# A fused two-layer block: x4's tokens centred by the weights, its feature order made behind the up projection, attention from reciprocals to projection by pairs of tiles

## What was changed

Centring. Because a layer normalisation takes off the mean of every token, x4 may come without it. The residual product takes `centre` (identity less 1/128) in place of `ident`, and the projection takes `wp_c` and a bias row from `bp_c`, which are `wp_t` and the bias with the mean over the output features taken off. VectorE makes both ahead of the first expert gate (`projection_weights`); GpSimd's bias splitting waits for `bp_c`. With a mean of zero the row maxima, minima, their centring and the shifts go; one reduction of the absolute value per half takes their place (`row_sizes`), both behind both halves' statistics. `normalise_residual` scales only; ScalarE takes half 0 in two portions around x4's second copy, and two tiles of half 1; VectorE takes the other two, scale only.

Feature order of x4. It can't come from the centred x4. `xT` and `aoT` are kept (half 0's normalised transposes go to `y0`, `aoT` lies two buffers further), and behind the last up pass TensorE computes `ident` x `xT` + `wp_t` x `aoT` in banks 6 and 7, four fp32 products of 512 columns. ScalarE copies them with the bias as a column (`bp_t`, a new column of `pa`) behind `floor_o`. The eight x4 transposes, the two copies behind `nx` and TensorE's wait for them go.

Pairs. Reciprocal, numerators, q's division, add, transposes, copy and projection run by pairs of tiles, with a semaphore step each; the second pair's reciprocal stands ahead of the first pair's add. `keep_warm` counts change: 2 and 3 ahead of the projections become 3 and 3; the 3 ahead of each x4 transposition become 10 ahead of the normalised half 0; the banks move. ScalarE's table load for Sigmoid stands between the two halves' copies of `aoT`, no longer behind the copy of x4.

```diff
@@ -28,8 +28,8 @@
-PA = {"wq": 0, "wkT": 128, "wvT": 256, "ctxT": 384, "rwT": 640, "bq": 648, "bk": 649}
-PA_COLS = 650
+PA = {"wq": 0, "wkT": 128, "wvT": 256, "ctxT": 384, "rwT": 640, "bq": 648, "bk": 649, "bp": 650}
+PA_COLS = 651
@@ -178,7 +178,7 @@
-            aoT.append(hidden[:, (4 + h) * 512:(5 + h) * 512])
+            aoT.append(hidden[:, (6 + h) * 512:(7 + h) * 512])
@@ -234,11 +234,13 @@
-        bp_t = sb("bp_t", [1, D])
-        row_max = sb("row_max", [128, HALVES, TILES])
-        row_min = sb("row_min", [128, HALVES, TILES])
-        far = sb("far", [128, 2, HALVES * TILES])
-        sizes = sb("sizes", [128, 2, HALVES * TILES])
+        bp_t = sb("bp_t", [128, 1])
+        wp_c = sb("wp_c", [128, D])
+        bp_c = sb("bp_c", [1, D])
+        wp_stats, bp_stats = sb("wp_stats", [128, 6]), sb("bp_stats", [1, 6])
+        wp_mean, bp_mean = sb("wp_mean", [128, 2]), sb("bp_mean", [1, 2])
+        row_size = sb("row_size", [128, HALVES * TILES])
+        sizes = sb("sizes", [128, HALVES * TILES])
@@ -455,12 +460,10 @@
-            for k, name in ((1, "bp1"),):
-                pool.wait_ge(tg_ready, 1)
-                link(pool.tensor_tensor(bp_t[:, :], R(name), tg[0:1, G_XATTN1:G_XATTN1 + 1].broadcast_to([1, D]),
-                                        ALU.mult))
-                link(pool.tensor_tensor(row_hi[:, k, :], bp_t[:, :], ones[0:1, 0:128], ALU.mult))
-                pool.tensor_tensor(row_lo[:, k, :], bp_t[:, :], row_hi[:, k, :].bitcast(f32), ALU.subtract)
+            for k in (1,):
+                pool.wait_ge(bpc_ready, 1)
+                link(pool.tensor_tensor(row_hi[:, k, :], bp_c[:, :], ones[0:1, 0:128], ALU.mult))
+                pool.tensor_tensor(row_lo[:, k, :], bp_c[:, :], row_hi[:, k, :].bitcast(f32), ALU.subtract)
@@ -490,10 +493,11 @@
                 for t in range(TILES):
-                    last = pool.tensor_tensor(by_head(qn[h])[:, t * HEADS:(t + 1) * HEADS, :],
+                    scaled = pool.tensor_tensor(by_head(qn[h])[:, t * HEADS:(t + 1) * HEADS, :],
-                                              r[:, t, :].unsqueeze(2).broadcast_to([128, HEADS, HD]), ALU.mult)
-                last.then_inc(qn_ready, 1)
+                                                r[:, t, :].unsqueeze(2).broadcast_to([128, HEADS, HD]), ALU.mult)
+                    if t % TPB == TPB - 1:
+                        scaled.then_inc(qn_ready, 1)
@@ -633,6 +637,7 @@
+            act.activation(bp_t[:, :], A("bp", 1), ACT.Copy, scale=tg[:, G_XATTN1:G_XATTN1 + 1]).then_inc(wp_ready, 1)
@@ -644,28 +649,32 @@
-            def normalise_residual(h):
-                act.wait_ge(shift_ready, norms_to(6) + h + 1)
-                for t in range(TILES - h):
-                    last = act.activation(xn[:, h * TILES + t, :], x4[:, h * TILES + t, :], ACT.Identity,
-                                          bias=shift[:, h, t:t + 1], scale=rstd[:, h, t:t + 1])
+            def normalise_residual(h, which):
+                act.wait_ge(x4_ready, h + 1)
+                act.wait_ge(rstd_ready, 7 + h)
+                for t in which:
+                    last = act.activation(xn[:, h * TILES + t, :], x4[:, h * TILES + t, :], ACT.Copy,
+                                          scale=rstd[:, h, t:t + 1])
-            for h in range(HALVES):
-                evac(aoT[h], bank[4 + h][:, :], aoT_mm, h + 1, aoT_ready)
+            def attention_columns(h):
+                for k in range(BPH):
+                    evac(pair(aoT[h], k), pair(bank[4 + k], k), aoT_mm, h * BPH + k + 1, aoT_ready)
+            attention_columns(0)
+            act.activation(table_load[:, 0:1], row[0:1, 0:1], ACT.Sigmoid)
+            attention_columns(1)
-            act.activation(table_load[:, 0:1], row[0:1, 0:1], ACT.Sigmoid)
+            normalise_residual(0, range(0, 2))
-            for h in range(HALVES):
-                normalise_residual(h)
-            evac(half(xT, 0), bank[6][:, :], xT_mm, 5, xT_ready)
+            normalise_residual(0, range(2, TILES))
+            normalise_residual(1, range(0, 2))
+            evac(half(y0, 0), bank[6][:, :], xT_mm, 5, xT_ready)
-            for h in range(HALVES):
-                evac(half(x4T, h), bank[4 + h][:, :], x4T_mm, h + 1, x4T_ready)
@@ -723,6 +732,10 @@
+            act.wait_ge(wp_ready, 2)
+            for h in range(HALVES):
+                act.wait_ge(x4T_mm, h + 1)
+                act.activation(half(x4T, h), bank[6 + h][:, :], ACT.Identity, bias=bp_t[:, :]).then_inc(x4T_ready, 1)
@@ -1031,6 +1044,22 @@
+            def projection_weights():
+                dve.wait_ge(pb_in, 16)
+                dve.wait_ge(row_in, 16)
+                step(dve.bn_stats(wp_stats[:, :], B("wpT")))
+                n = step(dve.bn_stats(bp_stats[:, :], R("bp1")))
+                dve.wait_ge(dve_step, n)
+                step(dve.bn_aggr(wp_mean[:, :], wp_stats[:, :]))
+                n = step(dve.bn_aggr(bp_mean[:, :], bp_stats[:, :]))
+                dve.wait_ge(dve_step, n)
+                dve.tensor_scalar(wp_c[:, :], B("wpT"), wp_mean[:, 0:1], tg[:, G_XATTN1:G_XATTN1 + 1],
+                                  ALU.subtract, ALU.mult).then_inc(wpc_ready, 1)
+                dve.tensor_scalar(bp_c[:, :], R("bp1"), bp_mean[0:1, 0:1], tg[0:1, G_XATTN1:G_XATTN1 + 1],
+                                  ALU.subtract, ALU.mult).then_inc(bpc_ready, 1)
+            projection_weights()
@@ -1078,39 +1107,39 @@
-            def sums_inverted(h):
-                for k in range(BPH):
-                    dve.wait_ge(nd_mm, h * BPH + k + 1)
-                    dve.reciprocal(inv[h][:, k * TPB:(k + 1) * TPB, :, :].rearrange("p t k a -> p t (k a)"),
-                                   nd(h, k)[:, :, NUM:]).then_inc(inv_ready, 1)
-            def attention(h):
-                for t in range(TILES):
-                    k = t // TPB
-                    dve.wait_ge(inv_ready, h * BPH + k + 1)
+            def sums_inverted(h, k):
+                dve.wait_ge(nd_mm, h * BPH + k + 1)
+                dve.reciprocal(inv[h][:, k * TPB:(k + 1) * TPB, :, :].rearrange("p t k a -> p t (k a)"),
+                               nd(h, k)[:, :, NUM:]).then_inc(inv_ready, 1)
+            def attention(h, k):
+                dve.wait_ge(inv_ready, h * BPH + k + 1)
+                for t in range(k * TPB, (k + 1) * TPB):
-            def add_q(h, n):
+            def add_q(h, k, n):
-                dve.wait_ge(qn_ready, h + 1)
-                dve.tensor_tensor(ao[h], ao[h], qn[h][:, :], ALU.add).then_inc(ao_ready, 1)
-            def row_extreme(t, h, op):
+                dve.wait_ge(qn_ready, h * BPH + k + 1)
+                dve.tensor_tensor(pair(ao[h], k), pair(ao[h], k), pair(qn[h], k), ALU.add).then_inc(ao_ready, 1)
+            def attended(h):
+                sums_inverted(h, 0)
+                n = attention(h, 0)
+                sums_inverted(h, 1)
+                add_q(h, 0, n)
+                add_q(h, 1, attention(h, 1))
+            def row_sizes(h):
-                return step(dve.tensor_reduce(t[:, h, :], tiles(x4, h), X, op))
-            def extremes_centred(h, n, m):
-                dve.wait_ge(dve_step, n)
-                step(dve.tensor_tensor(far[:, 0, h * TILES:(h + 1) * TILES], row_max[:, h, :], mv[:, h, :, 0], ALU.subtract))
-                dve.wait_ge(dve_step, m)
-                return step(dve.tensor_tensor(far[:, 1, h * TILES:(h + 1) * TILES], mv[:, h, :, 0], row_min[:, h, :], ALU.subtract))
+                return step(dve.tensor_reduce(row_size[:, h * TILES:(h + 1) * TILES], tiles(x4, h), X, ALU.max,
+                                              apply_absolute_value=True))
@@ -1119,29 +1148,22 @@
-            sums_inverted(0)
-            add_q(0, attention(0))
-            sums_inverted(1)
-            add_q(1, attention(1))
-            residual_statistics(0)
-            n = row_extreme(row_max, 0, ALU.max)
-            residual_statistics(1)
-            shifts(7)
-            extremes_centred(0, n, row_extreme(row_min, 0, ALU.min))
-            n = row_extreme(row_max, 1, ALU.max)
-            m = row_extreme(row_min, 1, ALU.min)
-            shifts(8)
-            n = extremes_centred(1, n, m)
+            for h in range(HALVES):
+                attended(h)
+            for h in range(HALVES):
+                residual_statistics(h)
+            row_sizes(0)
+            n = row_sizes(1)
-            link(dve.tensor_tensor_reduce(sizes[:, :, :], far[:, :, :],
-                                          rstd[:, :, :].rearrange("p h t -> p (h t)").unsqueeze(1).broadcast_to([128, 2, HALVES * TILES]),
+            dve.wait_ge(rstd_ready, 8)
+            link(dve.tensor_tensor_reduce(sizes[:, :], row_size[:, :], rstd[:, :, :].rearrange("p h t -> p (h t)"),
-            t = TOKENS // D - 1
-            dve.tensor_scalar(xn[:, t, :], x4[:, t, :], mv[:, 1, TILES - 1, 0:1], rstd[:, 1, TILES - 1:TILES],
```

(55 more changed lines are left out.)

## What the kernel has to compute

```python
    x = x + jnp.tanh(g_xattn[0]) * _L0_xattn_ref(_layernorm(x, axis=-1), ctx_1024, ...)
    x = x + jnp.tanh(g_ffn[0]) * _L0_ffn_ref(_layernorm(x, axis=-1), ...)
    x = x + jnp.tanh(g_xattn[1]) * _L1_xattn_ref(_layernorm(x, axis=-1), ctx_1024, ...)
    x = x + jnp.tanh(g_ffn[1]) * _L1_ffn_ref(_layernorm(x, axis=-1), ...)
    # _L1_xattn_ref: q and k are softmaxed within each head of 8 features
        D_inv = 1.0 / jnp.sum(q * k_cumsum, axis=-1, keepdims=True)
        kv = jnp.einsum('bhnd,bhne->bhde', k, v)
        out = q + jnp.einsum('bhnd,bhde->bhne', q, kv) * D_inv
        return out @ Wp.T + bp
    # _L1_ffn_ref: act_qdq rounds to steps of max|x| / 32767 over the whole tensor
        x = act_qdq(x)
        up = act_qdq(x @ lpbq_dequant(w_up).T)
        gate = act_qdq(x @ lpbq_dequant(w_gate).T)
```

## Baseline

| | us |
|---|---|
| median of 3 runs (lowest to highest) | 137.42 (137.28 to 137.87) |
| profiled execution | 137.44 |
| its span (first to last instruction) | 135.6 |

### Its profile

How to read it: one execution, slowest core, us unless ns; L and a number is a source line. 1 busy time by engine, 2 the same in 40 slices (tenths; PEclk the granted TensorE clock), 3 DMA queues, 4 the chain that set the end, 5 groups by cost and what they waited for, 6 DMA issues and landing times.

```text
span 135.6 us, 1958 instructions
## 1 busy us (share of the span) xinstructions
PE 112.7 (83%) x590; PEld 81.7 (60%) x590; DVE 112.6 (83%) x329; ACT 82.5 (61%) x159; POOL 38.1 (28%) x59
## 2 busy tenths in 40 slices
PE   6999989999999999999999999785999400059990
PEld 4587767466565788877665768664778200036670
DVE  5798988799419999999949698879788998799872
ACT  3344294917755658787636124249888999970730
POOL 1017402230359920059400292633011030100000
PEclk9999999999999999999999999999999985556998
DMA  4998000000248722333000000000000000000004
GB/s 117 301 408 321 3 0 0 0 0 5 82 166 320 274 73 94 64 99 80 0 5 0 0 0 2 0 0 7 0 0 0 0 2 0 0 0 0 5 0 155
DMA packets 4413, 8.76 MB, mean 65 GB/s; under 512 B 417, under 2 KB 1825, under 8 KB 4146
## 3 DMA queue, kind: packets, MB, share of 16 engines
q1 hardware_dynamic: 4400, 8.62, 18.8%
q10 hardware_dynamic: 2, 0.00, 0.0%
HBM read 8.07 MB, written 0.56 MB: 64 GB/s over the span
## 4 chain that ended last, share of the span: by engine, by line
PE 55%; DVE 23%; issue 9%; ACT 6%; POOL 4%; DVEq 0%; POOLq 0%
PE bank L1472 8%; PE bank L1421 6%; PE bank L1423 5%; PE bank L1426 5%; PE bank L1452 4%; PE bank L1303 3%; DVE amax_u L1167 3%; DVE amax_g L1167 3%; PE bank L1329 3%; PE bank L1324 2%; PE bank L1323 2%; POOL q_soft L493 2%; PE bank L1657 2%; DVE hidden L1212 2%; DVE nx L1217 2%
## 5 line engine op out<-in xcount | busy, mean ns | idle before, releaser
L1303 PE MATMUL bank<-zero 128*128 128x256 f16 x112 | 18.3, 316 | 14.9 <-ACT ng L717 13.6
L573 ACT ACTIVATE hidden<-bank 128x512 f32<-128x512 f32 x32 | 18.4, 592 | 12.3 <-PE bank L1426 11.1
L1303 PEld LDWEIGHTS bank<-zero 128*128 128x128 f16 x112 | 12.3, 113 | 18.5 <-ACT ng L717 14.0
L1421 PE MATMUL bank<-xhi,we_hi 128*128 128x512 f32 x32 | 17.1, 533 | 0.0
L1005 DVE TENSOR_TENSOR hidden<-hidden,q_exp 128x512 f32<-128x512 f32 x12 | 10.1, 868 | 4.8 <-DMA q_exp<-gates 2.9
L420 POOL TENSOR_TENSOR rstd<-var,neg_half 128x4 f32<-128x4 f32 x7 | 7.1, 1015 | 20.5 <-DVE var L769 20.5
L1423 PE MATMUL bank<-xhi,we_lo 128*128 128x512 f32 x32 | 12.6, 394 | 0.0
L1426 PE MATMUL bank<-xlo,we_hi 128*128 128x512 f32 x32 | 12.0, 395 | 0.0
L1472 PE MATMUL bank<-hidden,wexp 128*128 128x512 f32 x24 | 11.9, 592 | 0.0
L433 POOL TENSOR_TENSOR we_lo<-wexp,we_hi 128x256 fp32r<-128x256 f32 (+1 forms) x8 | 8.0, 1007 | 11.8 <-DVE gate L940 8.6
L579 ACT ACTIVATE high_parts<-hidden 128x512 fp32r<-128x512 f32 x12 | 7.6, 634 | 4.4 <-DVE hidden L1005 4.3
(11 more groups left out here) (277 smaller groups left out, 293.8 us busy)
## 6 DMA issues: line engine op xcount, KB each, us to landing
wexp<-in_experts SPq DMA_DIRECT2D x2, 1024.0 KB, 8.2
q_exp<-gates SPq DMA_DIRECT2D x6, 256.0 KB, 3.2
q_soft<-gates SPq DMA_DIRECT2D x6, 256.0 KB, 3.3
wq<-in_lpbq SPq DMA_DIRECT2D x1, 576.0 KB, 10.2
stream<-in_x SPq DMA_DIRECT2D x2, 256.0 KB, 3.9
xn<-gates SPq DMA_DIRECT2D x1, 512.0 KB, 6.6
x<-gates SPq DMA_DIRECT2D x1, 512.0 KB, 7.3
pa<-in_packa SPq DMA_DIRECT2D x1, 325.0 KB, 3.1
```

The source lines that it names most:

```text
L573: act.activation(ge[p % NB][:, :], bank[4 + p % NB][:, :], ACT.Gelu).then_inc(gelu_done, 1)
L1303: mm(bank[b][:, 0:256], zero16[:, 0:128], zero16[:, 0:256], start=True, stop=True)
L1421: mm(out_, w_hi[e][:, k], half(xhi, h), start=True, stop=False)
```

## Measured

The kernel now needs 1.0% less time.

The changed kernel takes 136.09 us (median of 8 executions, 135.86 to 136.48), the kernel before 137.37 beside it on the same chip. The ratio is 0.990, 95% interval 0.988 to 0.992. The forecast was 135.9 us, the range 135.4 to 136.9. The profiled execution took 136.13 us with a span of 134.3; 1.83 lie around it, as before.

What follows compares the result with a forecast made beforehand. From 83 to 97 us a chain of short steps across engines was taken to bound the kernel, the rest moving with `mul_x`. Centring's cumulative gain of 1.54, other parts zero: 137.44 - 1.54 = 135.9 us, range 135.4 to 136.9.

Steps and rivals of the forecast that it cites:

- The sum's 1.54: Total gain forecast, all from `mul_x` ready at 95.68 us; taken from 137.44 us.
- Pairs: Attention stage by pairs of tiles: nothing won, last `ao` at 89.2 us as now, including 0.2 for engines sharing SBUF.
- The first rival: VectorE and GpSimd take turns at SBUF in the attention: 0.84 in full, last `ao` 0.64 later, 136.6 us; chance 0.14.
- Behind the last `ao`: Last `ao` to projection end: 1.69 us instead of 2.62, gain 0.93, projection ending at 90.89; moved table load costs nothing.
- Centred x4: Normalisation: row extremes become two absolute maxima, ScalarE tile pitch 0.30, `diag` at 94.20, `mul_x` at 95.68; gain 1.54 us.
- what is late next is TensorE: Normalisation: transposes wait for the tile at 93.55; five keep-warms, then the maximum's broadcast at 94.66, `mul_x` 1.02 behind.
- x4T: x4's feature order made late: removed and added work on TensorE and ScalarE all lies in idle time; zero.
- 2.4 at most: Time of the four added fp32 products behind the last up pass, 592 ns each, inside 13.61 us of TensorE idle time.
- Weights: Six VectorE operations ahead of the first expert gate: 1.3 to 1.8 us within 1.88 idle, first multiply at 36.55; zero.
- the rival: Early weight operations push the experts, and what comes late stays late: 1.5 us at most, 137.4 us; chance 0.07.
- pause behind the table load: ScalarE pauses 1.28 us after the load, delaying half 1's copies; gain 1.1, 136.3 us (136.4 with the skill's figure); chance 0.03.
- The clock stayed at 1.00: Against the rival that TensorE's clock falls in a 1.6 us gap before half 0's transposes: 139.2 us; chance 0.05.

Runs made afterwards that it cites:

- e5: The change with the first pair's add put behind the second pair's numerators; 136.46 us, ratio to the kernel before 0.988 to 0.995.
- e1: The change with the pairs undone, reciprocal to projection by whole halves and keep-warms there as before; 136.28 us, ratio to before 0.990 to 0.996.
- e2: The kernel before with the pairs alone added; 137.27 us, ratio to before 0.997 to 1.004.
- e4: The change with the Sigmoid table load back behind x4's first copy; 136.30 us, ratio to before 0.991 to 0.996.
- e6: The change without the five keep-warm products ahead of the maximum's broadcast; 135.61 us, ratio to before 0.984 to 0.989.
- e3: The kernel before with only x4's feature order moved behind the last up pass; 137.75 us, ratio to before 1.001 to 1.006.
- e10: The change with the six early VectorE operations on the projection's weights done twice; 136.12 us, ratio to before 0.986 to 0.991.
- e7: The change without the five keep-warms ahead of the broadcast and with the first add behind the second pair's numerators; 136.33 us, ratio to before 0.988 to 0.993.
- e8: The change without the ten keep-warms ahead of half 0's normalised transposes, the five kept; 137.26 us, ratio to before 0.994 to 0.999.

## Afterwards

### Where the prediction was right and where not

From the first reciprocal on, forecast and measured: last `ao` 5.80 and 6.11, projection end 7.49 and 7.82, half 0's transposes 10.20 and 10.52, `diag` 10.52 and 10.84, broadcast 11.26 and 11.55, `mul_x` 12.28 and 12.47. So one term was off, and all that follows carried its 0.3 along, from `ao` through half 0's statistics to its `rstd` (forecast for 91.69, ready at 92.01) and ScalarE's tiles; the last step gave 0.1 back (0.92 from the broadcast to `mul_x`, not 1.02). The sum's 1.54 became 1.35; the two profiled executions differ by 1.31.

1. **Pairs.** The mis-sized term is the last `ao`. I took 0.2 for the sharing of the two engines on top of 89.00; 0.50 it was. GpSimd loses 0.17 in each half, which makes 0.34. The rest is short steps: a pair of numerators alone takes 0.49, where the 0.42 of the earlier trace rows were two in the middle of four, overlapping their neighbours. That the pairs win nothing at `ao` held; they lose 0.33 (5.78 to 6.11). (The first add's end, 85.20, is 0.1 short of the prices given for it, 84.89 and 0.42, but no later term hangs on it.) The first rival had the mechanism, but its 0.84 needs both adds wholly inside GpSimd's tiles; e5 shows that case, and even there a pair loses 0.27. The Trainium skill (SBUF — State Buffer, SBUF: two separate sides) has the shared ports as a lock, in which the later comer is fully blocked. The trace agrees in part: the add starts first (87.91 for 88.03) and keeps its 0.42, and GpSimd's tile, the later one, is lengthened, but by less than the overlap, 0.17 of 0.30. It is not always GpSimd that loses, as the earlier trace rows showed beforehand: there GpSimd's subtraction started at 40.95 and VectorE's multiply, from 41.46, took 1.22, where two of them take 1.29 in the earlier trace rows.

2. **Behind the last `ao`.** 1.69 forecast, 1.71 measured, and e1 and e2 show the pairs' 0.57 to 0.59 at the projection with either form of x4. How much of that arrives at `mul_x` the forecast did not say; e1 shows 0.27. The table load cost nothing where it stands, and e4 prices the alternative at 0.23 us.

3. **Centred x4.** The step "what is late next is TensorE" held: ScalarE's pitch is 0.30, the broadcast stands behind the transposes and the five keep-warms, and e6 shows that those five are worth 0.27. e1 shows that this part alone is four fifths of the gain (1.08 of 1.35).

4. **x4T.** That it is free held in the profiles: the change and e3 both have 28.07 from `mul_x` to `gmax_o`, and e3 has `mul_x` at 13.81. e3's median, 0.4% above before, leaves it open for the other executions. Its size was wrong: 592 ns is one record, and a product of 512 fp32 columns leaves two, at a pitch of 0.43. Four of them take 3.4 us, not "2.4 at most". The cover was 13.61, so it did not matter.

5. **Weights.** 1.3 to 1.8 forecast, 1.77 measured, at the upper end because `wp_c` took 0.75 beside GpSimd's split (0.35 without it, in e10). The multiply started 0.13 late, and e10 speaks against the rival: the experts absorb a first multiply 1.0 us late.

6. **The other rivals.** There is no pause behind the table load, neither of 1.28 nor of 1.38 us (the change and e4). The clock stayed at 1.00 in the change's profile, and none of its 8 executions (135.86 to 136.48) is longer by what a fall cost elsewhere, so the forecast held, but the reason that I gave was wrong: a pause of 1.6 us is not "far from" one that lowers it. e7's profile shows the lower level after 1.61, e8's after 2.70. The price that I gave, 3.3 us above the forecast, is too high as well: e8 costs 1.2 us by the medians and 1.30 in its profile (0.69 and 0.61), and the four executions of e2 at the lower clock lie 1.8 above the others.

### What to carry to other kernels

A step that becomes ready earlier saves only what the queue in front of its consumer lets through: here a maximum ready 1.63 us earlier was used 1.36 earlier, because filler products stood ahead of it. Price moved work by where it lands: in the profiles 3.4 us of products cost nothing behind the last up pass and 2.1 in front of the passes, by the wait they cause. Before a VectorE operation with two SBUF inputs is moved beside GpSimd's, check that it comes free of the whole instruction, or it lengthens just the operation that the next step waits for.

### What the runs showed of the hardware

- TensorE's granted clock can fall after short pauses, in some executions of a kernel and not in others. In e2's profile it fell with pauses of 0.82 us ahead of the second transposes of x4 and 1.07 ahead of the normalised ones (0.52 and 1.08 in the kernel before, at 1.00); by time and mean clock 4 of its 12 executions fell. In e7's profile it fell with 1.61, in those of the change (1.61) and e6 (1.60) it did not, and in e3's it stayed at 1.00 with 2.25. What decides it beside the pause stays open; the cost was 1.2 (e8) to 1.8 us (e2). The kernel before may have such executions too: beside e1, 4 of its 25 had a mean clock of 0.937 and took 137.62 to 138.13 us, but none of them was profiled.
- GpSimd's 128x512 split beside VectorE's gate multiplies, in e10, where the later multiplies fall on it:

```profile
34.65 1.28 POOL L438 TENSOR_TENSOR we_lo<-wexp,we_hi 128x512 fp32r<-128x512 f32 x1 [6.12 <-DVE gate L953]
37.48 2.59 POOL L438 TENSOR_TENSOR we_lo<-wexp,we_hi 128x512 fp32r<-128x512 f32 x1 [1.55 <-ACT we_hi L531]
```

  It took 2.59 in place of 1.28, 1.31 more, and the two multiplies beside it last 1.28: there GpSimd stood still for their whole length, though its instruction had started 0.18 earlier. A little later in the same profile it is VectorE that loses, beside a GpSimd subtraction of 128x256 that starts at 40.84 and keeps its 0.73:

```profile
40.89 1.23 DVE L1018 TENSOR_TENSOR hidden<-hidden,q_exp 128x512 f32<-128x512 f32 x1 [1.96 <-DMA q_exp<-gates]
```

  So who loses depends on how the two meet; what settles it at 37.48 no run here shows.
